# A selective scan whose per-state rows come over the partitions by DMA from lines in DRAM, not by TensorE products

**Trace summary.** The page is one execution under the profiler, slowest core; times in us unless marked ns, Lnnn a source line. Parts: engine busy times, 40 slices in busy tenths (PEclk is TensorE's granted clock), DMA queues, the critical chain, the costliest instruction groups (busy, mean ns, idle before and its releaser), DMA issues. The chain is left out here.

```text
span 1593.5 us, 30665 instructions
## 1 busy us (share of the span) xinstructions
PE 1163.3 (73%) x6884; PEld 714.3 (45%) x6884; DVE 1311.9 (82%) x6998; ACT 710.2 (45%) x1899; POOL 889.4 (56%) x1517
## 2 busy tenths in 40 slices
PE   4679895787777777879777777777777777455553
PEld 2134331232332333324676766666767676233221
DVE  4645565798998998976788888888888886999996
ACT  3522395646547456422533333333333334454531
POOL 1000010798998998974365656565656564444555
PEclk9879997789889898989555555555555556776655
DMA  3035230000000000006300000000000000000000
GB/s 95 7 99 181 86 91 10 1 0 1 0 0 1 1 0 1 0 20 136 40 0 7 3 3 7 0 7 0 7 0 7 7 0 7 1 6 6 6 6 7
DMA packets 80295, 34.07 MB, mean 21 GB/s; under 512 B 57668, under 2 KB 73527, under 8 KB 80023
## 3 DMA queue, kind: packets, MB, share of 16 engines
q1 hardware_dynamic: 80230, 33.42, 8.6%
HBM read 28.82 MB, written 4.33 MB: 21 GB/s over the span
## 5 line engine op out<-in xcount | busy, mean ns | idle before, releaser
L2587 DVE TENSOR_TENSOR_SCAN ls_st<-ls_a,ls_carry,ls_b_ps 128x512 f32<-128x512 f32 x192 | 234.0, 1258 | 27.9 <-ACT ls_a L2500 27.9
L2400 POOL TENSOR_TENSOR ls_qs<-ls_st,ls_qq 128x1024 f32<-128x1024 f32 x96 | 225.3, 2356 | 34.2 <-DVE ls_st L2587 19.9
L1967 ACT ACTIVATE tc_wb<-tc_state_ps 128x34 f32<-128x34 f32 x257 | 51.2, 199 | 324.1 <-PE tc_state_ps L1955 323.5
L2439 PE MATMUL ls_y_ps<-ls_qs,top_ident 128*128 128x512 f32 x384 | 185.3, 630 | 6.8 <-POOL ls_qs L2400 6.8
L2387 POOL TENSOR_TENSOR ls_a<-ls_sig,ls_nk 128x1024 f32<-128x1024 f32 x72 | 169.2, 2350 | 9.9 <-ACT ls_nk L2485 9.9
L2500 ACT ACTIVATE ls_a<-ls_a 128x1024 f32<-128x1024 f32 x96 | 100.9, 1055 | 160.2 <-POOL ls_a L2387 124.3
L1955 PE MATMUL tc_state_ps<-l1t_grad,l1t_up 128*64 128x17 f32 x1024 | 164.1, 268 | 0.0
L1955 PEld LDWEIGHTS tc_state_ps<-l1t_grad,l1t_up 128*64 128x64 f32 x1024 | 153.7, 227 | 0.0
L1943 PE MATMUL tc_p_ps<-tc_wb,l1t_ab 128*64 128x17 f32 x512 | 93.6, 264 | 75.8 <-DVE tc_wb L2043 72.7
L1803 POOL COPY l1t_raw<-l1t_kT 128x32 f32 (+1 forms) x65 | 13.6, 209 | 216.8 <-PE tc_state_ps L1955 216.8
L2439 PEld LDWEIGHTS ls_y_ps<-ls_qs,top_ident 128*128 128x128 f32 x384 | 79.9, 210 | 113.6 <-issue 97.1
(11 more groups left out here) (442 smaller groups left out, 3519.4 us busy)
## 6 DMA issues: line engine op xcount, KB each, us to landing
moe_share<-comb_scratch SPq DMA_DIRECT2D x64, 128.0 KB, 2.8
l_moe_w<-in_moe_w SPq DMA_DIRECT2D x34, 192.0 KB, 2.5
turned_scratch<-l1t_token SPq DMA_DIRECT2D x8, 256.0 KB, 3.0
l1t_rows<-turned_scratch SPq DMA_DIRECT2D x8, 256.0 KB, 5.4
emb_ids_i<-in_ids SPq DMA_DIRECT2D x1, 1024.0 KB, 4.9
l1t_raw<-in_cos SPq DMA_DIRECT2D x4, 256.0 KB, 3.4
l1t_tokens<-in_sin SPq DMA_DIRECT2D x4, 256.0 KB, 4.4
hidden_scratch<-l1t_zbar SPq DMA_DIRECT2D x8, 128.0 KB, 3.2
```

Of the source, the lines that this page charges most:

```text
L2400: nc.gpsimd.tensor_tensor(qs[n % QS][:], st[n % ST][:], qq[:, 2 * p:2 * p + 2, :], ALU.mult).then_inc(S["qs_ready"], 1)
L2439: mm = nc.tensor.matmul(y_ps[:], ident[:], qs[n % QS][:, j, :], start=False, stop=(p == PAIRS_N - 1 and j == 1))
L2587: V.tensor_tensor_scan(st[n % ST][:, j, :], a_[p][:, j, :], b_ps[:, j, :], carry[:, k % NT, 2 * p + j:2 * p + j + 1], ALU.mult, ALU.add).t ...
```

**Old kernel.**

- time, median of 3 runs (lowest to highest): 1595.52 us (1595.04 to 1596.18)
- profiled execution, time / span: 1595.6 / 1593.5 us
- busy over the span: VectorE, TensorE, GpSimd, ScalarE: 1311.9, 1163.3, 889.4, 710.2 us
- first negated decays of chunk 0 written (VectorE L2294): 256.66 us, for 0.69
- last instruction of the input stage (ScalarE L2254): 268.64 us, for 1.87
- first and second pair's scans start (L2587): 280.05, 292.35 us
- copies of rows (ScalarE L2485), three tiles, each 32 times: 17.4 + 17.3 + 17.3 us

**Computes.**

```python
def step(S, inp):
    x_t, dt_t, k_t, q_t = inp
    d = sigmoid(dt_t + dt_b)
    k2 = k_t * k_t
    d = d / (1.0 + d * jnp.sum(k2, -1, keepdims=True))
    S = S * (1.0 - d[:, :, None] * k2[:, None, :]) + (d * x_t)[:, :, None] * k_t[:, None, :]
    y_t = jnp.einsum('bdn,bn->bd', S, q_t) + Dp * x_t
    return (S, y_t)
...
xdbl = xc @ x_proj_w.T
dt_in, k, q = jnp.split(xdbl, [DT_RANK, DT_RANK + D_STATE], -1)
y = longhorn_scan(xc, dt_in @ dt_head_w.T, k, q, dt_head_b, D_param)
```

**Change tried.** The keys, queries and negated decays (8 lines each) are stored to three scratch tensors in DRAM: the queries whole, of the others chunk 0 first and the rest later. From there DMA reads one line of 512 tokens into all 128 partitions, 24 times per chunk. Chunk 0 is fetched by SyncE's program at the end of the input stage, the later chunks in the scan stage, each pair of rows after its last use. The bf16 parts, the 0/1 matrices, their casts and masks, the feeding products and the ScalarE copies are gone. ScalarE's logarithm waits for the spread products and no longer stands behind the parts. The row buffers are allocated for both stages.

```diff
+def fetch_keys(sp, broadcast, c, p):
+    cols = slice(c * CH, (c + 1) * CH)
+    for x in range(2 * p, 2 * p + 2):
+        sp.dma_start(broadcast["kk"][:, x, :], broadcast["k_lines"][x, cols].partition_broadcast(D)).then_inc(broadcast["kk_loaded"][p], 16)
 ...
-def longhorn_inputs(nc, dram, xn, xc, xd, xd_parts, picks, beside):
+def longhorn_inputs(nc, dram, xn, xc, xd, broadcast, beside):
 ...
                 beside(sp)
-                sp.wait_ge(S["picks_ready"], 1)
-                sp.dma_start(flat(picks_f[0][:]), dram["lh_pick_q"]).then_inc(S["last_pick_loaded"], 16)
+                sp.wait_ge(S["xd_stored"], 1)
+                sp.dma_start(broadcast["q_lines"], xd[64:64 + NS, :]).then_inc(broadcast["first_written"], 16)
+                sp.wait_ge(S["k_ready"], 1)
+                sp.dma_start(broadcast["k_lines"][:, 0:CH], xd[32:32 + NS, 0:CH]).then_inc(broadcast["first_written"], 16)
+                sp.wait_ge(S["nk2_ready"], 1)
+                sp.dma_start(broadcast["n_lines"][:, 0:CH], xd[96:96 + NS, 0:CH]).then_inc(broadcast["first_written"], 16)
+                sp.wait_ge(broadcast["first_written"], 48)
+                for p in range(NS // 2):
+                    fetch_decays(sp, broadcast, 0, p)
+                    fetch_keys(sp, broadcast, 0, p)
+                    fetch_queries(sp, broadcast, 0, p)
+                sp.wait_ge(S["k_ready"], NCH)
+                sp.dma_start(broadcast["k_lines"][:, CH:], xd[32:32 + NS, CH:]).then_inc(broadcast["rest_written"], 16)
+                sp.wait_ge(S["nk2_ready"], NCH)
+                sp.dma_start(broadcast["n_lines"][:, CH:], xd[96:96 + NS, CH:]).then_inc(broadcast["rest_written"], 16)
 ...
-                for c in range(NCH):
-                    cols = slice(c * CH, (c + 1) * CH)
-                    act.wait_ge(S["nk2_ready"], c + 1)
-                    nc.scalar.activation(part1[:, cols], xd[:, cols], ACT.Copy).then_inc(S["part1_ready"], 1)
 ...
+                act.wait_ge(S["spread_ready"], NCH)
                 nc.scalar.activation(xd[0:2 * NS, 0:T], flat(xl_ps[0:2 * NS]), ACT.Ln).then_inc(S["log_done"], 1)
 ...
                 beside(sp)
+                sp.wait_ge(broadcast["rest_written"], 32)
+                for c in range(1, NCH):
+                    for p in range(PAIRS_N):
+                        n = c * PER - PAIRS_N + p
+                        if p:
+                            sp.wait_ge(S["pool_a_ready"], n // PAIRS_N * POOL_A + p)
+                        else:
+                            sp.wait_ge(S["dve_a_ready"], n // PAIRS_N + 1)
+                        fetch_decays(sp, broadcast, c, p)
+                        sp.wait_ge(S["b_ready"], 2 * n + 2)
+                        fetch_keys(sp, broadcast, c, p)
+                        sp.wait_ge(S["qs_ready"], n + 1)
+                        fetch_queries(sp, broadcast, c, p)
 ...
                     if k % NT == 0:
-                        pool.wait_ge(S["taken"], row_at[k // NT, p, 1])
+                        pool.wait_ge(nk2_loaded[p], 32 * (k // NT + 1))
 ...
-                for p in range(PAIRS_N):
-                    for m in range(ITEMS):
-                        feed_row(0, p, m)
 ...
                 gate(0)
-                for m in range(ITEMS):
-                    take_row(0, 0, m)
                 add_one(0)
-                for p in range(1, PAIRS_N):
-                    for m in range(ITEMS):
-                        take_row(0, p, m)
 ...
-                    for row in refills(n):
-                        take_row(*row)
```

More of the change, by code:

```diff
@@ L2102, with fetch_queries, fetch_decays @@
 XD = 96 + K3
-def longhorn_inputs(nc, dram, xn, xc, xd, xd_parts, picks, beside):
+def fetch_keys(sp, broadcast, c, p):
+    cols = slice(c * CH, (c + 1) * CH)
+    for x in range(2 * p, 2 * p + 2):
+        sp.dma_start(broadcast["kk"][:, x, :], broadcast["k_lines"][x, cols].partition_broadcast(D)).then_inc(broadcast["kk_loaded"][p], 16)
+def fetch_queries(sp, broadcast, c, p):
+    cols = slice(c * CH, (c + 1) * CH)
+    for x in range(2 * p, 2 * p + 2):
+        sp.dma_start(broadcast["qq"][:, x, :], broadcast["q_lines"][x, cols].partition_broadcast(D)).then_inc(broadcast["qq_loaded"][p], 16)
+def fetch_decays(sp, broadcast, c, p):
+    cols = slice(c * CH, (c + 1) * CH)
+    for x in range(2 * p, 2 * p + 2):
+        sp.dma_start(broadcast["nk2"][:, x, :], broadcast["n_lines"][x, cols].partition_broadcast(D)).then_inc(broadcast["nk2_loaded"][p], 16)
+def longhorn_inputs(nc, dram, xn, xc, xd, broadcast, beside):
     with Scope(nc, "li") as s:
@@ L2119, in longhorn_inputs @@
         spread = s.sb("spread", [D, NCH, XD])
-        k_rows = s.sb("k_rows", [96, T])
+        k_rows = acc[0][0:96]
         sq = s.sb("sq", [XD, T])
         den, inv = s.sb("den", [D, CH]), s.sb("inv", [D, CH])
[L2123 to L2126, removed]
         xl_ps = s.ps("xl", [D, NCH, CH])
@@ L2132, in longhorn_inputs @@
                                    "xc_ready w_used xd_ready xd_stored cleared sq_done ks_ready log_done den_ready "
-                                   "spread_ready k_stored inv_ready k_ready nk2_ready part1_ready rest_ready part2_ready parts_ready "
-                                   "picks_loaded last_pick_loaded picks_ready").split()}
+                                   "spread_ready k_stored inv_ready k_ready nk2_ready").split()}
         w_loaded = (S["w_a"], S["w_b"])
@@ L2149, in _ @@
                         sp.dma_start(sum_k[:], dram["lh_sum_k"]).then_inc(S["x_loaded"], 16)
-                        sp.dma_start(masks[:], dram["lh_masks"]).then_inc(S["x_loaded"], 16)
                         sp.dma_start(flat(spread[:]), dram["lh_spread"]).then_inc(S["x_loaded"], 16)
-                for dst, src in zip(picks_f, ("lh_pick_nk2", "lh_pick_k")):
-                    sp.dma_start(flat(dst[:]), dram[src]).then_inc(S["picks_loaded"], 16)
                 beside(sp)
-                sp.wait_ge(S["picks_ready"], 1)
-                sp.dma_start(flat(picks_f[0][:]), dram["lh_pick_q"]).then_inc(S["last_pick_loaded"], 16)
+                sp.wait_ge(S["xd_stored"], 1)
[13 more added lines that the diff above has]
+                sp.dma_start(broadcast["n_lines"][:, CH:], xd[96:96 + NS, CH:]).then_inc(broadcast["rest_written"], 16)
             @block.gpsimd
@@ L2163, in _ @@
                 pool.memset(xd[:], 0.0).then_inc(S["cleared"], 1)
[L2164 to L2169, removed]
             @block.tensor
@@ L2195, in _ @@
                     if i == 2:
-                        pe.wait_ge(S["x_loaded"], 64)
+                        pe.wait_ge(S["x_loaded"], 48)
                     if i >= 2:
@@ L2266, in _ @@
                 dve.wait_ge(S["cleared"], 1)
-                dve.wait_ge(S["x_loaded"], 64)
+                dve.wait_ge(S["x_loaded"], 48)
                 K = slice(32, 32 + K3)
[L2270 to L2282, removed]
                 dve.wait_ge(S["ks_ready"], NCH)
@@ L2295, in _ @@
                                                    in1=xd[K, cols], op0=ALU.mult, op1=ALU.mult).then_inc(S["nk2_ready"], 1)
[L2296 to L2299, removed]
 def longhorn_weights(s):
@@ L2312, in fetch_longhorn, with longhorn_scan @@
         sp.dma_start(dst, dram[src]).then_inc(loaded, 16)
-def longhorn_scan(nc, weights, loaded, ident, xn, xc, xd, xd_parts, picks, h_red, beside):
+def longhorn_scan(nc, weights, loaded, ident, xn, xc, xd, broadcast, h_red, beside):
     PAIRS_N = NS // 2
-    ITEMS = 6
     TILES = NCH * NT
@@ L2326, in longhorn_scan @@
         d_diag = s.sb("d_diag", [D, NT, D])
-        nk2, kk, qq = (s.sb(n, [D, NS, CH]) for n in ("nk2", "kk", "qq"))
+        nk2, kk, qq, nk2_loaded, kk_loaded, qq_loaded = (broadcast[x] for x in (
+            "nk2", "kk", "qq", "nk2_loaded", "kk_loaded", "qq_loaded"))
         zg = [s.sb(f"zg{b}", [D, CH]) for b in range(2)]
@@ L2346, in longhorn_scan @@
         LOADED = 16 * 5
-        def refills(n):
-            out = []
-            for p in range(PAIRS_N):
[L2351 to L2358, removed]
-            for m in range(ITEMS):
-                feeds += 1
-                row_at[0, p, m] = feeds
-        for n in range(N):
-            for row in refills(n):
[L2364 to L2368, removed]
+        z_at = {k: k + 1 for k in range(TILES)}
         with nc.Block() as block:
@@ L2396, in _ @@
                     if k % NT == 0:
-                        pool.wait_ge(S["taken"], row_at[k // NT, p, ITEMS - 1])
+                        pool.wait_ge(qq_loaded[p], 32 * (k // NT + 1))
                     if n >= QS:
@@ L2405, in _ @@
                 pe.wait_ge(loaded, LOADED)
[L2407 to L2412, removed]
                 def project_dt(k):
@@ L2450, in _ @@
                     c, i = k // NT, k % NT
-                    for row in refills(n):
-                        feed_row(*row)
                     if p == 1 and k + 1 < TILES:
@@ L2455, in _ @@
                     if p == 1:
```

(24 more changed lines are left out.)

**After the run.** Change in run time: +1.6%.

The changed kernel takes 1621.22 us (median of 4 runs, 1619.08 to 1622.55) against 1595.85 us of the kernel before in the same session: ratio 1.0158, 95% interval 1.014 to 1.0175. It is slower by 25 us where 20 us less were forecast.

A forecast was written before the change was run, and what follows sets the result against it. VectorE and GpSimd were taken as nearly full in the scan (81.2 and 79.3 of 82 us), gains only at chunk changes and start: 1595.5 - 15 - 9 + 4 + 3 - 2 = about 1576 us, range 1564 to 1592.

The forecast's parts named there:

- DMA keeps up; a chunk's 6.3 MB take about 23 us: Scan: a chunk's 24 rows land in about 23 us over about eight 4.1 us pairs; 1 us waiting allowed per change.
- 26 issues at 0.6 us end the input stage near 275, 4 us lost: Input stage end: decays stored by about 260, then SyncE's 26 issues end near 275 against 270.5, 4 us lost.
- The changes of chunk give 5 us each: Scan's three changes of chunk: rows landing without ScalarE's copies save about 5 us each, 15 us in all.
- Nine us less in the first tile, without the queue of copies: Scan start: rows already in place remove GpSimd's 8.0 us and VectorE's 8.7 us waits, 9 us less.
- 2 us from a shorter tail of waiting behind the first tile: After the first tile: a shorter tail of waiting, 2 us less in the sum.
- The warning that repeated lines at 180 GB/s, with issues held by full queues, would make it slower: Changes and start: 35 us per chunk, some 10 us late at each change, 10 at start, about 1603; slower 0.12.
- the 3 and 4 of the main sum: Losses in the sum: 1 us waiting at each of three changes, and 4 us from the later input stage end.

**Why the prediction was wrong.**

The main cause: each row was brought by reading one 2 KB line of DRAM 128 times, and here such reads kept all DMA engines busy at only about 170 GB/s. With 128 distinct lines of zeros in place of the repeated line, the engines moved 391 GB/s and the kernel took 1565.8 us, where it takes 1621.2 as changed and 1595.9 before. With nothing changed from that but the addresses, one line of the same zeros read 128 times: 155 GB/s and 1631.9 us.

- "DMA keeps up; a chunk's 6.3 MB take about 23 us." This step failed. It took the best slice of the old trace, 272 GB/s, which was weights with a place of their own for every partition, and the 2.8 us landing of a repeated line for 64 partitions, issued in a stage where the engines were a little over half busy (0.57). Neither showed repeated reads at full load. At about 170 GB/s a chunk takes 37 us; rows landed about 10 us after their issue.
- "26 issues at 0.6 us end the input stage near 275, 4 us lost." The step was right that SyncE would end the stage, and mis-sized by a factor of five (its own figures, 26 issues from 260, give 5 us and not 4). SyncE issued the first DMAs in 0.4 us each, then one in 1.5 us, the pace at which rows moved. The stage ended at 292.3 instead of 270.5, 22 us lost. With 18 of the 24 fetches moved behind the stage end, the first scan started at 269.6 and not at 300.6, and the time fell to 1610.7 us: there the first tile waited for rows, and the changes of chunk kept the run behind the kernel before.
- "The changes of chunk give 5 us each." The sign failed, by the same cause: they cost 13.8 us more over the three. That a gain was there was right: with the later fetches left out, the same scan took 362.5 us from the second tile to the last one's start, where the kernel before took 382.8 and the changed one 396.6.
- "Nine us less in the first tile, without the queue of copies." This held: 9.8 us, from 22.8 to 13.0 between the first and the second tile's decay products.
- "2 us from a shorter tail of waiting behind the first tile." No such term was seen apart from the 9.8: from the second to the third tile both kernels take 16.5 us.
- The warning that repeated lines at 180 GB/s, with issues held by full queues, would make it slower named what happened. It gave 1603 us, but its own terms, 30 us at the changes and 10 at the start in place of the 3 and 4 of the main sum, add up to about 1610; the rest is mainly that it put 10 us on the start where 22 were lost. It was treated as the unlikely case though the old trace had no saturated transfer of this kind to rule it out.

The sum as measured: +21.6 at the start, -9.8 in the first tile, +13.8 at the changes, so +25.6 us at the last tile and +25.4 us in the span.

**What to carry to other kernels.**

Price a DMA by a transfer of the same kind, not the same size: rows repeated over the partitions from one line in DRAM ran here at less than half the rate of distinct lines. Read the share of busy DMA engines beside the GB/s: 178 GB/s at a share of 0.57 in an earlier stage left room, 170 at 1.02 did not. DMAs issued at the end of a stage hold that stage when the engines fall behind, so issue what is not needed at once behind the stage end. Where rows must be repeated, 16 copies of a line brought true rows at 265 GB/s and took away nearly all waits at the changes of chunk, but writing the copies has to be paid in time.

**What the runs showed of the hardware.**

- All DMA engines busy: 164 to 172 GB/s from 24 lines that are each read 128 times, 155 from a single line, 265 from 16 copies, 391 from 128 distinct lines, always in 2 KB pieces to 128 partitions. The page "HBM Reference" of the Trainium skill, section "Specifications (TRN2)", puts a core that streams alone at about 425 GB/s; the 391 is near that, and for repeated lines the measurement decides. Why repeated reads are slow was not measured. It is not the repetition alone: with every line stored in 8 copies, each copy read 16 times, about half of the engines moved 199 GB/s (share 0.53), for each engine as much as with distinct lines. An earlier stage of the kernel before moved 178 GB/s at 0.57, with over half of its bytes from lines that are each read 64 times.
- A source with 8 as its outermost count ran at a DMA share of 0.53; with 16 it was 0.96.
- A DMA issue of SyncE grew from 0.4 to 1.5 us while the repeated lines moved slowly; with 128 distinct lines the same issues took 0.4 to 0.65 us. About six transfers were then outstanding, by an estimate: 10 us from issue to landing, and one landed each 1.5 us.
- Storing 8 partitions of SBUF into 16 copies each went slowly: the rates per slice (GB/s, 250 to 320 us in 40 slices) of the kernel with 16 copies stay mostly between 37 and 70 until the fetches begin at 282.6:

```profile
GB/s 0 37 37 70 42 42 66 42 42 66 42 56 56 49 54 84 61 43 8 107 180 314 279 287 280 280 277 282 277 295 289 287 324 142 49 46 53 49 91 78
```
